# Four gate/up weights loaded one by one during the O-projection, the fourth unit's up projection last, the last denominators two groups later

## The diff under test

Weights 3 to 6 are loaded one at a time, after the O-projection groups 11, 15, 19 and 23, not all after the last P·V matmul. The denominators of the last head's second half come after group 11, not after group 9. Of the first four units, the up projection of the fourth unit (weight 7) comes after all others, for both halves; its two Silu results are kept till then.

```diff
-    for m in range(3, 7):
-        we_load(m, pv_tok[16 * H - 1])
...
-        if n == 9:
+        if n == 11:
             denominators(H - 1, 1, 1)
+        if n in (11, 15, 19, 23):
+            we_load(n // 4 + 1, o_pe[n])
...
-    def gated(hc, hf, gb, ub):
+    def gate_out(hc, hf, gb):
         sl = (2 * hc + hf) % 4
         wt("s", gb[1], sil_free.get(sl))
         bank_free[gb[0]] = sil = act(SIL.r(sl * 512, 512), PS.r(gb[0] * 512, 512), AF.Silu, sS)
+        return sil
+
+    def up_out(hc, hf, sil, ub):
+        sl = (2 * hc + hf) % 4
         wt("v", ub[1], sil)
...
     B8 = [6, 7, 2, 3, 4, 5, 0, 1]
+    sil3 = []
     for hf in range(2):
-        for hc in range(4):
+        for hc in range(3):
             gb = eproj(hc, 0, hf, B8)
             ub = eproj(hc, 1, hf, B8)
-            gated(hc, hf, gb, ub)
+            up_out(hc, hf, gate_out(hc, hf, gb), ub)
+        sil3.append(gate_out(3, hf, eproj(3, 0, hf, B8)))
+    for hf in range(2):
+        up_out(3, hf, sil3[hf], eproj(3, 1, hf, B8))
...
-            g_tok = gated(hc, hf, gbs[hf], ubs[hf])
+            g_tok = up_out(hc, hf, gate_out(hc, hf, gbs[hf]), ubs[hf])
```

## What the kernel has to compute

```python
x = L0_attn_x                       # (4, 2048, 2048) f32
def attn(x):                        # 16 heads of 128
    q, k, v = x @ w_q.T, x @ w_k.T, x @ w_v.T
    p = softmax(q k^T / sqrt(128))
    return (p v) @ w_o.T
def ffn(x):                         # 8192 hidden units
    return (silu(x @ w_gate.T) * (x @ w_up.T)) @ w_down.T
x = x + layernorm(attn(layernorm(x)))
x = x + layernorm(ffn(layernorm(x)))
```

## Where the time went without the edit

| | |
|---|---|
| time, median of 3 runs | 2292.55 us |
| lowest run | 2291.7 us |
| the profiled execution | 2292.51 us |
| its span, slowest core (core 1) | 2290.6 us |
| spans of cores 0 to 7 | 2280.8, 2290.6, 2279.3, 2289.4, 2280.4, 2288.6, 2279.2, 2289.9 us |
| TensorE matmuls busy | 2245.5 us, 98% |
| VectorE busy | 573.4 us, 25% |
| ScalarE busy | 567.3 us, 25% |
| GpSimd busy | 132.4 us, 6% |
| TensorE's share of the chain that ended last | 91% |

### Its profile

How to read it: one execution, slowest core, us unless ns; L and a number is a source line. 1 busy time by engine, 2 the same in 40 slices (tenths; PEclk the granted TensorE clock), 3 DMA queues, 4 the chain that set the end, 5 groups by cost and what they waited for, 6 DMA issues and landing times.

```text
span 2290.6 us, 26631 instructions; the slowest of 8 cores (2279.2 to 2290.6 us)
## 1 busy us (share of the span) xinstructions
PE 2245.5 (98%) x10528; PEld 1019.4 (45%) x10528; DVE 573.4 (25%) x771; ACT 567.3 (25%) x743; POOL 132.4 (6%) x252
## 2 busy tenths in 40 slices
PE   6999999999999999999999999999999999999998
PEld 3544444444444444444444444444444444444443
DVE  6400045455454566600101000011100000000005
ACT  4411266666666551200000000000000000000003
POOL 0000000000000000000000000000000010000000
PEclk9999999999999999999999999999999999999999
DMA  9720021412314266544444444444444374435446
GB/s 267 165 38 1 10 37 28 65 28 42 60 28 65 37 134 182 142 77 75 80 75 74 79 78 74 76 80 75 74 79 78 65 141 71 83 67 86 74 79 257
DMA packets 61689, 190.49 MB, mean 83 GB/s; under 512 B 21632, under 2 KB 21632, under 8 KB 56448
## 3 DMA queue, kind: packets, MB, share of 16 engines
q0 software_dynamic: 36864, 134.27, 35.3%
q1 hardware_dynamic: 8064, 50.34, 6.3%
q10 hardware_dynamic: 16640, 4.20, 1.1%
HBM read 302.06 MB, written 16.78 MB: 139 GB/s over the span
## 4 chain that ended last, share of the span: by engine, by line
PE 91%; DMA 2%; issue 2%; DVE 2%; ACT 2%; ACTq 1%; DVEq 0%; SPq 0%; POOLq 0%
PE ps L167 91%; ACTq L643 1%; DMA xs<-xb 1%; DMA wvs<-wv 1%; ACT kt L173 0%; DVE xn L634 0%; DVE st L590 0%; ACT tt L170 0%; DVE st L232 0%; DMA ring<-wd 0%; ACT pt L170 0%; DMA we<-wu 0%; DVE st L616 0%; DVE xr L611 0%; ACT pvc L173 0%
## 5 line engine op out<-in xcount | busy, mean ns | idle before, releaser
L167 PE MATMUL ps<-ln3t,we 128*128 128x512 bf16 x3872 | 837.7, 380 | 4.1 <-DMA we<-wu 4.1
L167 PEld LDWEIGHTS ps<-ln3t,we 128*128 128x128 bf16 x3872 | 379.2, 98 | 462.5 <-issue 6.8
L167 PE MATMUL ps<-ln1t,w 128*128 128x512 bf16 x1536 | 371.7, 379 | 3.3 <-ACT kt L173 3.3
L170 ACT ACTIVATE pt<-ps,kon 128x1024 bf16<-128x1024 f32 x256 | 285.1, 1114 | 190.4 <-PE ps L167 190.4
L170 ACT ACTIVATE sil<-ps 128x512 f32<-128x512 f32 x128 | 76.3, 597 | 787.9 <-PE ps L167 787.5
L167 PEld LDWEIGHTS ps<-ln1t,w 128*128 128x128 bf16 x1536 | 148.3, 98 | 189.9 <-issue 15.5
L167 PE MATMUL ps<-wvs,ln1t 128*128 128x512 bf16 x1024 | 226.3, 382 | 3.9 <-DMA wvs<-wv 3.9
L167 PE MATMUL ps<-ring,gb 128*128 128x512 bf16 x1024 | 221.8, 379 | 1.0 <-DMA ring<-wd 1.0
L167 PE MATMUL ps<-ring,ga 128*128 128x512 bf16 x1024 | 222.1, 379 | 0.4
L167 PEld LDWEIGHTS ps<-wvs,ln1t 128*128 128x128 bf16 x1024 | 100.1, 98 | 123.7 <-issue 7.8
L167 PEld LDWEIGHTS ps<-ring,gb 128*128 128x128 bf16 x1024 | 100.1, 98 | 122.1 <-issue 1.5
(11 more groups left out here) (59 smaller groups left out, 883.6 us busy)
## 6 DMA issues: line engine op xcount, KB each, us to landing
ring<-wd POOLq DMA_DIRECT2D x64, 512.0 KB, 6.0
we<-wu POOLq DMA_DIRECT2D x61, 512.0 KB, 5.9
we<-wg POOLq DMA_DIRECT2D x60, 512.0 KB, 6.0
xs<-xb SPq DMA_DIRECT2D x16, 1024.0 KB, 14.8
wvs<-wv POOLq DMA_DIRECT2D x16, 512.0 KB, 12.3
w<-wq POOLq DMA_DIRECT2D x16, 512.0 KB, 6.4
w<-wk POOLq DMA_DIRECT2D x16, 512.0 KB, 6.2
xr<-xb SPq DMA_DIRECT2D x8, 1024.0 KB, 7.0
```

Source lines behind the costliest of these rows:

```text
L167: return op("t", lambda e: e.matmul(dst, lhsT, rhs, start=start, stop=stop), ctr)
L170: return op("s", lambda e: e.activation(dst, src, fn, bias=bias, scale=scale), ctr)
```

## A guess before measuring

The prediction took TensorE (98% busy) to bound the kernel, so only its idle time around the change counted. A gain of 7.5 us less 1, about 6.5 us, took 2292.55 to 2286 us, range 2280 to 2291.

## Timing with the edit

About level: a run takes 0.46% less time than it did.

| | before | after |
|---|---|---|
| time, median | 2294.18 us | 2281.9 us |
| lowest run | 2291.7 us | 2280.66 us |
| span of the slowest core, profiled | 2290.6 us | 2278.8 us |
| spans of cores 0 to 7 | 2280.8, 2290.6, 2279.3, 2289.4, 2280.4, 2288.6, 2279.2, 2289.9 us | 2277.1, 2278.5, 2278.5, 2278.3, 2276.7, 2278.3, 2278.8, 2277.8 us |

The ratio of the times is 0.9954, 95% interval [0.9942, 0.9966]: some 10.6 us less. In the profiled executions the four cores that took 2289 to 2291 us gained 10 to 12 us each, the other four 0.4 to 4 us, and all eight now end within 2.1 us of each other.

What follows compares the result with a forecast made beforehand.

Steps and rivals of the forecast that it cites:

- the main cause: Fourth unit's first up projection: 4.14 us weight wait plus 1.63 us in the 16 matmuls behind; both should go.
- The price of the slow matmuls: The 16 matmuls behind the weight wait: 1.63 us lost at a lowered clock in core 1, 1.6 us in core 7.
- The 7.5 us that the sum uses: Gain before the deduction, beside 5.8 us given for core 1 and 7.7 us for core 7.
- The 1 us held back for the last transpose: Second half's gate/up groups: last transpose lands 3 us ahead in core 1, less in core 7; 1 us off the gain.
- The waits in the O-projection: Moved denominators remove a 1.22 us wait; the later 3.10 us wait, set by ScalarE and its transposes, takes it back.
- That 1.2 us comes back: O-projection: the 1.2 us saved by moving the denominators returns at the later 3.10 us wait, set by ScalarE's transposes.
- Zero for the single loads: Four weight loads added between the later transposes: counted as zero, since none is needed before 957.
- the strongest way to end slower: Single loads meet transposes, each holding ScalarE some 3 us longer; 25th O-projection group waits 10 us or more; time near 2297.

## Looking back

### Why the prediction was right, and where it was short

The time was forecast at 2286 us (2280 to 2291), 6.5 us below the 2292.55 us of before; it came to 2281.9 us, a ratio of 0.9954 [0.9942, 0.9966] or 10.6 us less. The direction and the main cause were right, the gain was put too low.

- **The main cause: TensorE's wait for the weight of the fourth unit's up projection (weight 7), and the slow matmuls behind it.** The load of this weight is issued only when the last transpose has landed; before, TensorE stood 4.1 to 6.3 us for it on the four slowest cores, and in core 1 needed 5.11 us for 16 matmuls that take 3.46 us at full clock. Moving this projection behind all others, with nothing else changed, gave a ratio of 0.9962 [0.9945, 0.9979], 8.7 us. Leaving it in its place and only issuing its load over 20 us sooner gave 0.9964 [0.9949, 0.9978], 8.3 us. Two different ways to be rid of one wait give one gain.
- **Where the time sits, by core.** In the eight kernels profiled, with eight cores each, a core's span less the moment at which it starts gate/up, less its wait for weight 7 and what the matmuls behind it lost, is always 1336.0 to 1337.4 us. So only two things differ between the kernels: when gate/up starts, and what is lost at weight 7. In core 1 the span fell by 12.1 us, of which 5.8 us at weight 7 and 5.5 us by the earlier start (941.97 against 947.46).
- **The price of the slow matmuls: right in core 1, too low elsewhere.** The prediction took core 1's 1.6 us for core 7 as well, 7.7 us in sum there. In core 7 the 16 matmuls took 6.40 us from start to start, 2.9 us more than at full clock, so wait and slow matmuls cost it 9.0 us; in cores 3 and 5 they cost 8.1 and 7.8 us. The 7.5 us that the sum uses lies between 5.8 and 7.7, and the prediction does not say how it was chosen.
- **The clock.** In core 1 the granted clock was 0.81 from 972 to 981 us before, behind the wait of 4.14 us, and is 1.00 there now. TensorE's own weight loads ahead of the slow matmuls came 0.43 us apart, twice the 0.216 us of full clock: the lower of the two levels, 1.2 GHz. The Trainium skill's page "TensorE: Matmul & The Clock Gate", section "Wait — 56ns, not 53.3ns?", gives 426.7 ns from start to start for 512 columns while the array is cold; the trace agrees with 0.43 us. Eight matmuls at this pace cost 8 x 0.21 = 1.7 us, the 1.63 us that the prediction had taken from the rows. Three of these weight loads, core 1 before:

```profile
976.31 0.15 PEld L167 LDWEIGHTS ps<-ln3t,we 128*128 128x128 bf16 x1 [0.27 <-issue]
976.74 0.15 PEld L167 LDWEIGHTS ps<-ln3t,we 128*128 128x128 bf16 x1 [0.28 <-issue]
977.16 0.15 PEld L167 LDWEIGHTS ps<-ln3t,we 128*128 128x128 bf16 x1 [0.27 <-issue]
```

- **The 1 us held back for the last transpose: not needed.** The second half's groups now start some 24.2 us after the first gate/up group. In core 1 that is 966.1 us, and the last transpose's landing released the loads that wait for it at 966.16, so the margin was nil and not the 3 us that the prediction gave it; but no core of the profiled run waited for it. The step was right that this bound is near, and wrong in its size: gate/up had moved forward by 5.5 us and the landing by only 2.7 us. With the order and the denominators changed and the four loads left together, core 1 did wait 0.74 us for it.
- **The waits in the O-projection: mis-sized.** The prediction let the 3.10 us wait at O-projection group 24 stand and grow by 1.2 us, since ScalarE's transposes set it. With the whole change it is 0.53 us in core 1 and at most 0.3 us in the seven others, and the 1.0 to 1.5 us at group 10 are gone. With them went 1.4 us that the 128 matmuls behind core 1's 3.10 us wait had lost at a lowered clock (29.19 us at 0.95 from 915 to 947 us, now 27.79 at 1.00). The third and fourth transposes hold ScalarE 3.72 and 3.75 us in core 1, where they held it 6.54 and 7.35; the second holds it longer (10.06 against 7.38), but TensorE has slack at that point. In all eight cores the third and fourth together hold it 6.0 to 7.5 us with the whole change, and in the other seven kernels profiled, the one before among them, it was 8.1 to 14.5 us in every core but one (7.5): only the three edits together relieve them. How much of this is in the time is small and not settled: the whole change is 1.9 us ahead of the new order alone by the ratios, whose intervals overlap, and 1.7 us by the mean over cores (2278.2 against 2279.9 us).
- **"That 1.2 us comes back": right, by another way.** The prediction expected it back at group 24. Moving the denominators alone took the wait at group 10 off every core and changed nothing in the time, 1.0001 [0.999, 1.0012], mostly because the wait for the weight had become longer (3.9 to 6.9 us on seven of eight cores): partly as TensorE came to it sooner, partly as the last transpose came later. With the new order beside it the denominators gave nothing either (0.9969 against 0.9962).
- **"Zero for the single loads": wrong.** Loading the four weights one by one, with nothing else changed, made the kernel slower, 1.0041 [1.0016, 1.0066]; with the new order beside it the gain of the order was lost again, 0.9997 [0.9967, 1.0027]. Only together with the moved denominators did the single loads do no harm (with all three, 0.9954), and there they may help, as the kernel without them came to 0.9969 with an overlapping interval. The harm is mainly single cores that take 2297 to 2312 us. That it comes from transposes held up by a load issued in the midst of them fits the order of issue in the traces (0.22 us ahead of the second transpose with the whole change, 1.18 us behind its start with the denominators back) but was not tried. The prediction named this as the strongest way to end slower, by an O-projection wait of 10 us or more; no profile shows such a wait, and its 2297 us is a little below what the runs with such a core took (2300 to 2302 us with the new order, 2300 to 2314 without it). That no such core shows in the whole change rests on four runs.
- **Which core counts.** Before, in the profiled run, four cores waited 4.1 to 6.3 us for the weight and ended at 2289 to 2291 us, four waited 1.0 to 2.4 us and ended at 2279 to 2281. The time is that of the slowest core, so the gain was 10 to 12 us of the slow four, not the 6.8 us by which the mean over all eight fell in the profiled runs (2284.8 to 2278.0).

### What to carry to other kernels

When the first use of a buffer that comes free late sits in the middle of work that could be done in another order, do the rest first; or issue its load as soon as the buffer is truly free, not when a convenient later event has passed: both gave the same 8 us here. A wait ahead of such a point was worth nothing here while another engine's chain set the point: find which chain releases the load before counting any gain upstream of it. When a kernel has eight cores, price a loss on each of them: the same wait and its slow matmuls cost 1.0 to 9.0 us here, and the slowest core pays. Try the parts of a change alone and in pairs: here a part that costs 9 us alone did no harm, in four runs, beside another that is worth nothing alone.

### What the runs showed of the hardware

- The issue of a transposing DMA holds ScalarE for very different times in one kernel: 1.68, 7.38, 6.54, 7.35, 1.38, 2.04, 1.95 and 1.84 us for the eight equal transposes of core 1 before. The second to fourth are the long ones in most cores of all kernels, though an x load is issued beside the fifth as well (at 927.15); with the denominators alone moved, the second held it only 1.9 to 2.1 us in four cores. Why these is open.
- A 512 KB weight load beside a transpose could lengthen its hold, but did not always: with weight 7 loaded early, the seventh transpose took 3.0 to 4.4 us in all eight cores, against 1.8 to 2.0. The second transpose took 7.8 to 10.1 us in all eight cores with a load issued 0.2 us ahead of it, and 5.4 to 7.5 us with the load 1.2 us behind its start, no more than the 5.4 to 7.4 us with no such load in the kernel before.
- Single cores can fall 20 us behind at a mean clock only 0.004 lower (0.994 against 0.998) while the other seven are undisturbed.
- The length of a wait did not settle whether the clock fell behind it. With the single loads alone, core 4 waited 1.99 us for weight 7 and needed 5.14 us for the 16 matmuls behind it (granted clock 0.83 from 965 to 975 us), while core 1 waited 3.30 us and needed 3.45 us (clock 1.00).
